# Scatters moved up in GpSimd's order, integer output rows, and a last norm on VectorE and ScalarE alone, in a two-layer transformer with experts

### What does this kernel compute?

```python
# layer 0: delta rule mixer; then (ffn) attention, 16 heads, and 8 experts, top 1
x = _layernorm(x + _L0_attn_ref(x, ...), axis=-1)
x = _layernorm(x + _L0_ffn_ref(x, ...), axis=-1)
# layer 1: retention-like attention, 8 heads, a decay mask; then 8 experts
x = _layernorm(x + _L1_attn_ref(x, ...), axis=-1)
x = _layernorm(x + _L1_ffn_ref(x, ...), axis=-1)

def _L1_ffn_ref(x, Wr, br, ln_g, ln_b, W1, b1, W2, b2):
    xt = x.reshape(-1, x.shape[-1])
    router_probs = jax.nn.softmax(xt @ Wr + br, axis=-1)
    gates = jnp.max(router_probs, axis=-1, keepdims=True)
    idx = jnp.argmax(router_probs, axis=-1)
    onehot = jax.nn.one_hot(idx, E, dtype=xt.dtype)
    mu = jnp.mean(xt, axis=-1, keepdims=True)
    var = jnp.mean(jnp.square(xt - mu), axis=-1, keepdims=True)
    xn = (xt - mu) * jax.lax.rsqrt(var + LN_EPS) * ln_g + ln_b
    h = jnp.einsum('te,td,edf->tf', onehot, xn, W1) + b1[idx]
    h = jax.nn.relu(h)
    y = jnp.einsum('te,tf,efd->td', onehot, h, W2) + b2[idx]
    y = y * gates
    return y.reshape(tokens_shape + (y.shape[-1],))
```

### What does the change do?

Three things. The token numbers are written as integers into the 129th column and stay integers, so that VectorE's minimum gives integer rows and GpSimd converts nothing (one small copy on VectorE, `spare_rows`, is new for each expert stage). In both attention stages a group's scatters move up in GpSimd's order: in layer 0 ahead of the next group's residual and scaling, in layer 1 from step 3, behind `norm5` of the next group, to step 1, ahead of its `next_var`. In the last norm all four quarters' multiply and add are VectorE's.

```diff
@@ layer 0 attention, GpSimd @@
-                nc.gpsimd.tensor_copy(h_all[:, :, P], c("token_ids")).then_inc(numbered, 1)
+                nc.gpsimd.tensor_copy(h_all[:, :, P:P + 1].bitcast(I32), c("token_ids").unsqueeze(2)).then_inc(numbered, 1)
                 for g in range(-1, GROUPS + 2):
...
                     if here(g):
                         add_bias(g)
-                    if here(g - 1):
-                        add_residual(g - 1)
-                        scale_x2(g - 1)
                     if here(g - 2):
                         if g == 2:
                             pool.wait_ge(numbered, 1)
                         pool.wait_ge(h_up, g - 1)
                         weights.scatter(pool, h_all, g - 2)
+                    if here(g - 1):
+                        add_residual(g - 1)
+                        scale_x2(g - 1)
@@ ExpertWeights.fill @@
-        self.nc.gpsimd.memset(empty[:, :, P:P + 1], float(2 * REGION_ROWS)).then_inc(self.filled, 1)
+        self.nc.gpsimd.memset(empty[:, :, P:P + 1], 1.0).then_inc(self.filled, 1)
@@ experts, GpSimd @@
-                def keep_row(j):
+                for j in range(SLOT_TILES):
                     pool.wait_ge(rows_bound, j + 1)
-                    nc.gpsimd.tensor_copy(row[:, j:j + 1], row_f[:, j:j + 1]).then_inc(rows_kept, 1)
-
-                for j in range(SLOT_TILES):
-                    if j == 0:
-                        keep_row(0)
-                    if j + 1 < SLOT_TILES:
-                        keep_row(j + 1)
-                    pool.wait_ge(rows_kept, j + 1)
                     pool.wait_ge(y_kept, j + 1)
                     nc.gpsimd.indirect_dma_start(slots_out, bass.IndirectOffsetOnAxis(ap=row[:, j:j + 1], axis=0), y_all[:, j, :], None).then_inc(y_out, 16)
-                if norm:
-                    for k in (2, 3):
-                        pool.wait_ge(y_here[k], 16)
-                        nc.gpsimd.tensor_tensor(norm.y[:, step(k), :], norm.y[:, step(k), :],
-                                                norm.scale[:, step(k)].unsqueeze(2).broadcast_to([P, n_tiles, P]), ALU.mult).then_inc(y_scaled, 1)
-                        pool.wait_ge(y_scaled, k - 1)
-                        nc.gpsimd.tensor_tensor(norm.y[:, step(k), :], norm.y[:, step(k), :], norm.a[:, step(k), :], ALU.add).then_inc(y_added, 1)
@@ experts, VectorE @@
-                    nc.vector.tensor_tensor(row_f[:, j:j + 1], x_all[:, j, P:P + 1], c("empty_ids")[:, j:j + 1], ALU.min).then_inc(rows_bound, 1)
+                    nc.vector.tensor_tensor(row[:, j:j + 1], x_all[:, j, P:P + 1].bitcast(I32), spare_rows[:, j:j + 1], ALU.min).then_inc(rows_bound, 1)
...
                 split_bias()
+                ch.link(nc.vector.tensor_copy(spare_rows[:, :], c("empty_ids")))
                 keep_tokens(0)
...
                 def vary(k):
                     tiles = range(k * n_tiles, (k + 1) * n_tiles)
-                    if k < 2:
-                        dve.wait_ge(y_here[k], 16)
-                        for t in tiles:
-                            last = nc.vector.scalar_tensor_tensor(norm.y[:, t, :], norm.y[:, t, :], norm.scale[:, t:t + 1], norm.a[:, t, :], ALU.mult, ALU.add)
-                        ch.link(last)
-                    else:
-                        dve.wait_ge(y_added, k - 1)
+                    dve.wait_ge(y_here[k], 16)
+                    for t in tiles:
+                        last = nc.vector.scalar_tensor_tensor(norm.y[:, t, :], norm.y[:, t, :], norm.scale[:, t:t + 1], norm.a[:, t, :], ALU.mult, ALU.add)
+                    ch.link(last)
@@ layer 1 attention, GpSimd @@
                             norm_heads(g - 1, n // 2)
                         if here(g - 1) and n == 1:
                             add_bias(g - 1)
+                        if here(g - 3) and n == 1:
+                            pool.wait_ge(h_up, g - 2)
+                            weights.scatter(pool, h_all, g - 3)
                         if here(g - 2) and n == 1:
                             next_var(g - 2)
                         if here(g - 2) and n == 3:
                             if g >= 3:
                                 pool.wait_ge(h_up, g - 2)
                             norm5(g - 2)
-                        if here(g - 3) and n == 3:
-                            pool.wait_ge(h_up, g - 2)
-                            weights.scatter(pool, h_all, g - 3)
```

More of the change, by code:

```diff
@@ L1649, in experts @@
         x_all, row = s.sb("x_all", [P, SLOT_TILES, P + 1]), s.sb("row", [P, SLOT_TILES], I32)
-        row_f = s.sb("row_f", [P, SLOT_TILES])
+        spare_rows = s.sb("spare_rows", [P, SLOT_TILES], I32)
         x_t = [s.sb(f"x_t{k}", [P, P]) for k in range(2)]
@@ L1660, in experts @@
         y_here = [s.sem(f"y_here{k}") for k in range(STEPS)]
-        y_added, y_scaled, y_varied, y_logged, y_rooted, y_shifted, y_normed, y_last, stored = (s.sem(n) for n in (
-            "y_added", "y_scaled", "y_varied", "y_logged", "y_rooted", "y_shifted", "y_normed", "y_last", "stored"))
+        y_varied, y_logged, y_rooted, y_shifted, y_normed, y_last, stored = (s.sem(n) for n in (
+            "y_varied", "y_logged", "y_rooted", "y_shifted", "y_normed", "y_last", "stored"))
         step = lambda k: slice(k * n_tiles, (k + 1) * n_tiles)
```

### Where does the old version spend its time?

One profiled execution on the slowest core, in us unless ns is written; L12 is line 12 of the kernel. 1 busy time (PEld: TensorE's weight loads), 2 busy tenths in 40 slices (PEclk: granted clock), 3 DMA queues, 4 the chain that ended last, 5 costly groups with the idle time before them and its releaser, 6 DMA issues. The chain is left out here.

```text
span 848.4 us, 24519 instructions
## 1 busy us (share of the span) xinstructions
PE 569.4 (67%) x10042; PEld 416.8 (49%) x10042; DVE 404.0 (48%) x1372; ACT 346.7 (41%) x803; POOL 246.3 (29%) x297
## 2 busy tenths in 40 slices
PE   4997656654677678328887886279287888644970
PEld 2446545644334433225555554269145656534970
DVE  2657632231121652763162644446457667543645
ACT  1345200100233244125555654157157876513533
POOL 1001602980000000042131425427401131572652
PEclk9998875595588589558999999579689998856995
DMA  8920000000000000068000000031593000002113
GB/s 189 154 48 3 5 5 4 5 4 5 3 2 3 2 1 0 0 237 335 2 2 1 2 14 13 22 89 46 173 380 135 2 1 2 14 23 71 55 38 99
DMA packets 48846, 46.38 MB, mean 55 GB/s; under 512 B 24512, under 2 KB 41216, under 8 KB 48736
## 3 DMA queue, kind: packets, MB, share of 16 engines
q1 hardware_dynamic: 44704, 37.99, 16.3%
q0 software_dynamic: 2496, 5.13, 1.8%
q10 hardware_dynamic: 1536, 1.69, 0.7%
HBM read 20.68 MB, written 24.11 MB: 53 GB/s over the span
## 5 line engine op out<-in xcount | busy, mean ns | idle before, releaser
L1169 ACT ACTIVATE attn_probs<-psum,attn_bound 128x768 f32<-128x768 f32 x64 | 56.2, 898 | 50.9 <-PE psum L1023 50.9
L400 PE MATMUL psum<-mixer_br,mixer_at 32*32 32x64 f32 (+1 forms) x2560 | 46.2, 233 | 30.6 <-issue 30.6
L400 PEld LDWEIGHTS psum<-mixer_br,mixer_at 32*32 32x32 f32 x2560 | 41.8, 126 | 33.6 <-issue 33.6
L1709 POOL DMA_INDIRECT expert_out<-y_all,moe_row x46 | 44.9, 975 | 38.6 <-DVE y_all L1848 27.4
L1734 PE MATMUL psum<-moe_x_t,moe_w_now 128*128 128x128 f32 x368 | 52.6, 289 | 0.2 <-DVE moe_x_t L1829 0.2
L2142 ACT ACTIVATE attn_scores<-attn_scores,attn_minus_top 128x128 f32<-128x128 f32 (+1 forms) x128 | 47.9, 454 | 6.1 <-DVE attn_minus_top L2364 6.1
L1734 PEld LDWEIGHTS psum<-moe_x_t,moe_w_now 128*128 128x128 f32 x368 | 47.6, 202 | 1.1 <-DVE moe_x_t L1829 0.6
L2359 DVE CUSTOM_DVE_ANT_0 attn_scores<-psum,attn_params_decay 128x128 f32<-128x128 f32 (+1 forms) x128 | 37.9, 351 | 17.8 <-PE psum L1984 17.7
L1748 PE MATMUL psum<-weights_w,moe_hid 128*128 x276 | 38.4, 276 | 0.9 <-DVE y_all L1848 0.9
L2136 ACT COPY attn_probs_t<-psum 128x384 f32<-128x384 f32 x64 | 27.5, 480 | 25.9 <-PE psum L1994 25.9
L578 POOL TENSOR_TENSOR mixer_work<-v_t 128x512 f32<-128x512 f32 x4 | 4.2, 1040 | 109.2 <-PE psum L469 109.2
(11 more groups left out here) (420 smaller groups left out, 1525.6 us busy)
## 6 DMA issues: line engine op xcount, KB each, us to landing
sorted<-empty SPq DMA_DIRECT2D x18, 967.5 KB, 14.0
project_tri<-taps_padded SPq DMA_DIRECT2D x4, 1024.0 KB, 16.1
weights_w<-experts_W SPq DMA_DIRECT2D x2, 2048.0 KB, 9.6
moe_x_all<-sorted SPq DMA_DIRECT2D x46, 64.5 KB, 1.9
x_all<-x SPq DMA_DIRECT2D x4, 256.0 KB, 6.7
x_all<-expert_out SPq DMA_DIRECT2D x4, 256.0 KB, 3.8
res_all<-expert_out SPq DMA_DIRECT2D x4, 256.0 KB, 3.5
out<-x_all SPq DMA_DIRECT2D x4, 256.0 KB, 2.3
```

What stands on the lines that cost most here:

```text
L400: last = nc.tensor.matmul(level(b)[hs, n, cols], at[hs, b * SCH + n, :], br[hs, b * SCH + n, cols], start=True, stop=True)
L1169: nc.scalar.activation(probs[:, N % SLOTS, :, :], psum[:, 2 * (N % 2):2 * (N % 2) + 2, 0:SC], ACT.Exp, bias=bound[:, 2:3], scale=float(HD0 ...
L1709: nc.gpsimd.indirect_dma_start(slots_out, bass.IndirectOffsetOnAxis(ap=row[:, j:j + 1], axis=0), y_all[:, j, :], None).then_inc(y_out, 16)
```

### How fast was the old version?

| what | before |
| --- | --- |
| time, median of 3 runs | 854.38 us (845.31 to 856.63) |
| the profiled execution: its time, its span | 850.22 us, 848.4 us |
| granted TensorE clock, share of full speed | 0.81 |
| busy: TensorE, VectorE, ScalarE, GpSimd | 67%, 48%, 41%, 29% |
| L1634, 32 scatters into the sorted buffer | 31.4 us busy, 0.98 us each |
| L1709, 46 scatters of outputs | 44.9 us busy, 0.98 us each |
| L1700, 46 conversions of rows | 9.2 us busy, 0.20 us each |
| first four tiles of L1865 (first quarter of the last norm) | 1.14 us |
| L1716 and L1713, two each (last norm on GpSimd) | 2.5 and 2.1 us |

### Faster or slower?

| what | before | after |
| --- | --- | --- |
| time, median of 20 runs each | 851.57 us (845.28 to 856.63) | 857.92 us (851.29 to 861.33) |
| the profiled execution's span | 848.4 us | 856.8 us |
| granted TensorE clock in it | 0.81 | 0.80 |

What follows compares the result with a forecast made beforehand. GpSimd, in order and mostly not the bottleneck, was to matter only at the attention stages' ends and in the last norm: 7.0 - 0.9 - 1.2 - 1.9 = 3.0 us slower; 856 us expected, range 848 to 863.

Steps and rivals of the forecast that it cites:

- a sum of 3.0 us slower: Whole kernel: 7.0 us lost at layer 1's attention end, less gains of 0.9, 1.2 and 1.9 us; inside 2%.
- the main mechanism: Layer 1's attention end: scatters ahead of the next norm's variance delay ScalarE, the heads' squares and later slots; 7.0 us lost.
- Layer 1's end of attention: Last groups of layer 1's attention: group 2's slots 5.0 us later, ScalarE's copy 8.9 us later, 7.0 us lost.
- Layer 0's end: End of layer 0's attention: group 3's scatters need VectorE's slots, so 0.9 us gained, not four scatters' 5.0 us.
- the two times that the prediction names: Layer 0's attention end: VectorE has group 3's slots at 545.29; their scatters started at 546.28 before the change.
- The expert stages: Both layers' expert stages: TensorE sets the pace, conversions hidden; last outputs leave about 0.6 us sooner per layer, 1.2 us gained.
- The last norm: Last norm: second quarter shrinks by 3.3 us without GpSimd, VectorE takes eight more tiles (2.3 us); 1.9 us gained.
- the limit named beside it: Last norm: ScalarE's order limits the rest, so the last normalising ends at 842.0 instead of 843.9.
- The way in which it could have been 872 us: Layer 1's earlier rounds: GpSimd waits for slots, holding up ScalarE 5 to 9 us in each of two more groups.

### Why was the prediction right, and where terms of it were off?

The prediction was 856 us, 848 to 863, made of a sum of 3.0 us slower and the spread of the runs before; measured were 857.92 us and 6.1 us slower (ratio 1.0072, 1.0049 to 1.0095). Side, range and the main mechanism held; the sum was half of what was measured, and no term of it had the right size. That 856 lies so near 857.92 is in part luck: with 3.0 us for the change it stands for a kernel before of 853 us, whose median over 20 executions is 851.57, and this error made up for a part of the other. The terms as the traces show them, told one by one below, add up to 9.0 - 0.3 - 2.5 = 6.2 us.

**The main cause, measured.** In layer 1 a group's four scatters were put ahead of the next group's variance in GpSimd's order. Put on the kernel before by itself, this move made it slower by a ratio of 1.0137 (1.0088 to 1.0187), and lengthened the last stretch of layer 1's attention, up to the first load of expert tiles, from 37.07 to 46.16 us; with the move taken back and everything else of the change kept, the kernel was faster than before, ratio 0.9955 (0.9924 to 0.9985). An engine that runs in order does not do the scatters for nothing: the first batch (about 5 us) delays the variance, for which ScalarE waits 5.03 us, and the squares of the last group's heads; behind these two comes the work after which VectorE finds the very slots for which GpSimd then waits 6.08 us before the next batch, again ahead of a variance, for which ScalarE waits 6.46 us. With the scatters right behind the variance the squares alone made the slots as late, and the second wait of ScalarE was 0.60 us.

**Layer 1's end of attention, said to cost 7.0 us: it costs 9.0 us in the pair of traces.** The chain was the right one: group 2's slots came 4.9 us later (said 5.0) and ScalarE's last copy 9.3 us later (said 8.9). Two things were not in the sum, and together they make the difference of 2.0 us (0.4 us more at ScalarE's copy, 1.0 in the router, 0.8 at the last wait, less 0.2 as four scatters take 4.8 us and not 5.0). A scatter that waits for VectorE starts 0.8 us after the slots are written (760.01 to 760.79, and 773.37 to 774.16); the sum had let it start at once, as it nearly does behind an operation of GpSimd itself (0.15 us). And one router operation of VectorE took 1.17 us instead of 0.19, because it ran beside a wide operation of GpSimd: the last slots, said to come 8.9 us later, came 10.3 us later. When the variance was put first and the scatters right behind it, this second loss grew: the stretch was 44.31 us where 41.6 had been worked out, three such operations took 1.39, 1.20 and 0.92 us, and with GpSimd kept quiet at that point they took 0.19 us each. The 9.0 us hold a little of TensorE's clock as well: with the scatters in their old place the same stretch was 37.07, 38.08 and 38.39 us in three kernels, and most of that spread lies in its first 4 to 5.5 us, where the granted clock was 1.00, 0.90 and 0.79. Behind them the stretch was 32.8 to 33.2 us in these three, and 41.3 and 41.6 us in the two with the scatters ahead of the variance, so the order itself costs 8.1 to 8.8 us.

**Layer 0's end, said to gain 0.9 us and not 5.0 (the two times that the prediction names are 0.99 us apart): right that the four scatters are not gained.** The slots are the limit. The scatters began 0.95 us after the start of the slots' conversion, where they had begun 1.16 us after it: 0.2 us there and 0.1 us in the issue of the rest, 0.3 us in all. (From that start to the first load of expert tiles it was 9.28 us before and 8.96 after; in two other kernels with the old order it was 9.29 us, in two with the new one 8.96 and 8.97.) The trace shows the first load of expert tiles 0.68 us earlier, the rest being slots that came 0.36 us earlier from the start of the kernel. The term was too large by the same wait of 0.78 us between slots and scatter.

**The expert stages, said to gain 0.6 us each at their end: nothing is gained.** The 0.6 us were named without a row. From the last copy of outputs to the first multiply-add of the norm it was 6.51 us and is 6.56. GpSimd's conversion of rows was hidden. The last scatter of outputs starts 1.37 us after VectorE's last copy before and 1.28 us after, since an output scatter starts about 0.75 us after its copy with or without a conversion in between, and the last three follow each other every 1.26 to 1.33 us, near the pace of GpSimd's issue. The stages were even 0.75 and 0.76 us longer in this pair of traces, in which TensorE's clock rose later after the change. Granted clock in the first slices of 4 us of layer 1's expert stage, before and after (the columns are the slice, its length, TensorE's busy time with the count, the clock, and the DMA's share and rate):

```profile
772.49:776.49 4.00, 2.00 (x7) 0.50 0.19 35
776.49:780.49 4.00, 3.50 (x22) 0.64 0.48 115
780.49:784.49 4.00, 4.00 (x39) 1.00 0.50 119
```

```profile
782.61:786.61 4.00, 1.99 (x7) 0.50 0.21 35
786.61:790.61 4.00, 3.67 (x18) 0.50 0.49 115
790.61:794.61 4.00, 4.00 (x36) 0.93 0.53 127
```

0.50 is the lower of the two levels, 1.2 GHz, and 1.00 is 2.4 GHz. After 13.5 and 12.2 us of idle TensorE both stages start at the lower one; by these shares it rises about 6.9 us into the stage before and 8.6 us after. An estimate from that: 1.7 us more at half the clock are worth up to 0.85 us, as much as the stage grew. Why it rose later here was not settled. Across the other kernels the same stage was 51.30, 51.04 and 50.58 us long with integer rows and 51.79 and 50.83 us with GpSimd's conversions, so the two kinds cannot be told apart; neither the integer rows nor layer 0's order was run alone.

**The last norm, said to gain 1.9 us: it gains 2.5 us.** The reason was right. With this part alone on the kernel before, the second quarter's four multiply-adds fell from 4.50 to 1.11 us and the norm, from its first operation to the end, from 18.7 to 16.3 us. What was off is the limit named beside it, that ScalarE's order would hold the end back: VectorE's quarters follow each other every 2.4 us, and ScalarE, with 2.1 us of work for each (0.30, 0.20 and 1.63 us), stood idle 0.34 us before each root. From the first multiply-add to the end of the last normalising it was 14.2 us and is 11.7.

**The way in which it could have been 872 us did not happen.** It said that GpSimd would wait for slots in layer 1's earlier rounds as well. Only one batch of layer 1's scatters comes ahead of the last stretch. Its slots were ready, it ran from 716.49 us on, and the squares of the heads behind it began 0.4 us after ScalarE's copy, where it had been 0.1 us. From the third group's first squares, ahead of this batch, to the last group's it was 26.37 us before and 26.36 after, so it cost nothing. The 1.07 us by which the stretch up to the last group's squares is longer in this pair of traces lie ahead of the third group's squares (105.50 and 106.58 us), where none of layer 1's scatters has run yet.

On VectorE and GpSimd side by side the page "SBUF — State Buffer" of the Trainium skill, section "Who interferes with whom", says that a VectorE instruction with two inputs in SBUF contends with a GpSimd instruction that reads SBUF, as the second input comes through an interface that both share. The traces agree: two-input operations took 0.92 to 1.39 us instead of 0.19 beside GpSimd's `tensor_tensor`, while a `tensor_reduce` (one input) that ran wholly beside one kept its 0.29 us. One input did not spare every operation: a `tensor_scalar` took 0.86 us instead of 0.17 and ended with GpSimd's operation.

### What carries over to other kernels?

Before work is moved up in the order of an in-order engine, ask what stands behind it there, and whether the work moved depends on that very thing through other engines; here scatters waited for slots which waited for a variance and for squares that stood behind the scatters of the group before, and 15.7 us less work on GpSimd still ended 6.1 us slower. An early place is a gain only where the work's inputs are there already: in layer 0 GpSimd stood ready 5 us early and 0.3 us was gained. And a wide two-input operation of GpSimd beside short two-input operations of VectorE on the critical path costs up to about its own length each time, so taking such work off GpSimd at the end of a kernel is worth more than its busy time says (4.50 us to 1.11 us for one quarter, against 2.3 us more for the two quarters that VectorE took over).

### What did the hardware show that was not expected?

- GpSimd's indirect DMA starts 0.76 to 0.79 us after the VectorE operation that it waits for has ended (760.01 to 760.79; 773.37 to 774.16; 830.16 to 830.92), but 0.15 us after a wide operation of GpSimd itself (0.28 us once, and 0.51 us after the short ones of the variance) and 0.30 us after the indirect DMA before it. A `tensor_tensor` of GpSimd that waits for ScalarE starts within 0.1 us. Behind such a wait the scatter therefore starts 0.6 us later than behind GpSimd's own work.
- VectorE operations on 32 elements a partition, 0.19 us by themselves, took up to 1.39 us beside GpSimd's 1.05 to 1.32 us operations; not the size of the short operation but that of the other engine's sets the price.
- TensorE's granted clock came back 1.7 us later in one trace than in the other in layer 1's expert stage (8.6 us into the stage instead of 6.9), and about 2.2 us later in layer 0's, and the stages were 0.75 us longer. The first part of the last attention stretch, with the same order of work, took 4.26 us at a granted clock of 1.00 and 5.49 us at 0.79. Differences of that size between two traces are not to be put down to a change.
